# First layer's shared expert in eight steps of two token tiles, the first step inside the norm

**Profile.** One profiled execution on the slowest core, in us unless ns is written; L12 is line 12 of the kernel. 1 busy time (PEld: TensorE's weight loads), 2 busy tenths in 40 slices (PEclk: granted clock), 3 DMA queues, 4 the chain that ended last, 5 costly groups with the idle time before them and its releaser, 6 DMA issues.

```text
span 354.5 us, 6147 instructions
## 1 busy us (share of the span) xinstructions
PE 308.5 (87%) x1598; PEld 244.6 (69%) x1598; DVE 230.3 (65%) x786; ACT 183.2 (52%) x551; POOL 119.0 (34%) x134
## 2 busy tenths in 40 slices
PE   1993757698999999999989529999999999999996
PEld 1783546376876777778867415488888877877875
DVE  4789869847453334333289278358888888777756
ACT  3767638582346455555345710156767557775320
POOL 1123221700315323445032000755554036666500
PEclk9997856998999999999999956589999999999999
DMA  8792000389202211111797200232322012222287
GB/s 252 240 423 118 0 0 2 95 377 350 86 27 77 59 46 45 61 61 59 238 459 297 90 0 0 78 87 75 89 77 77 0 43 92 93 74 91 90 339 256
DMA packets 15313, 44.52 MB, mean 126 GB/s; under 512 B 3120, under 2 KB 9520, under 8 KB 14640
## 3 DMA queue, kind: packets, MB, share of 16 engines
q1 hardware_dynamic: 9200, 30.67, 22.9%
q0 software_dynamic: 4608, 12.59, 11.4%
q10 hardware_dynamic: 1472, 0.87, 0.9%
HBM read 34.68 MB, written 9.44 MB: 124 GB/s over the span
## 4 chain that ended last, share of the span: by engine, by line
PE 72%; DVE 14%; DMA 5%; issue 3%; ACT 2%; SPq 1%; POOL 1%; DVEq 0%; ACTq 0%; POOLq 0%
PE bank L1269 55%; PE bank L1266 12%; DMA space<-results 3%; PE bank L1474 2%; PE bank L1564 2%; DMA space<-in_ctxt 2%; DVE space L847 1%; PE bank L1551 1%; DVE space L900 1%; DVE amq L801 1%; SPq L434 1%; DVE stats L776 1%; DVE topi L939 1%; DVE space L872 1%; DMA results<-space,result_i 1%
## 5 line engine op out<-in xcount | busy, mean ns | idle before, releaser
L1269 PE MATMUL bank<-space 128*128 (+4 forms) x650 | 159.7, 386 | 2.1 <-DVE space L881 0.5
L1269 PEld LDWEIGHTS bank<-space 128*128 128x128 f32 (+1 forms) x650 | 110.5, 186 | 26.4 <-issue 3.8
L481 POOL DMA_INDIRECT space<-ln_rows,token_i x48 | 45.7, 952 | 88.1 <-DVE token_i L1008 46.9
L1266 PE MATMUL bank<-cst,space 128*128 128x128 f32 (+1 forms) x285 | 55.8, 288 | 13.4 <-DMA space<-in_ctxt 7.3
L1126 DVE SCALAR_TENSOR_TENSOR space<-space,keep,bank 128x256 f32 x86 | 41.3, 480 | 39.8 <-PE bank L1269 24.2
L488 POOL DMA_INDIRECT results<-space,result_i x48 | 46.7, 973 | 54.9 <-DVE space L1126 54.3
L1266 PEld LDWEIGHTS bank<-cst,space 128*128 128x128 f32 (+1 forms) x285 | 38.9, 148 | 26.9 <-issue 11.5
L655 ACT ACTIVATE space<-space 128x128 f32<-128x128 f32 x71 | 22.1, 311 | 42.0 <-DVE space L1146 42.0
L1146 DVE TENSOR_SCALAR space<-bank 128x256 f32<-128x256 f32 x71 | 30.2, 425 | 15.5 <-PE bank L1269 12.8
L613 ACT COPY space<-space 128x256 f32 x86 | 35.5, 413 | 0.9 <-ACT space L607 0.7
L661 ACT COPY space<-bank 128x128 f32<-128x128 f32 (+1 forms) x86 | 24.8, 289 | 18.7 <-PE bank L1266 18.3
(11 more groups left out here) (198 smaller groups left out, 391.4 us busy)
## 6 DMA issues: line engine op xcount, KB each, us to landing
space<-in_w SPq DMA_DIRECT2D x1, 6528.0 KB, 20.4
space<-in_w SPq DMA_DIRECT2D x1, 6144.0 KB, 19.4
space<-results SPq DMA_DIRECT2D x8, 512.0 KB, 6.7
space<-in_gu SPq DMA_DIRECT2D x1, 3520.0 KB, 11.5
ln_rows<-ln SPq DMA_DIRECT2D x8, 256.0 KB, 10.9
space<-results SPq DMA_DIRECT2D x8, 256.0 KB, 4.6
space<-in_dn0a SPq DMA_DIRECT2D x1, 1408.0 KB, 14.5
xr<-in_x SPq DMA_DIRECT2D x4, 256.0 KB, 6.0
```

The source lines that it names most:

```text
L481: nc.gpsimd.indirect_dma_start(xg[:, j % RING, :], None, ln_rows[f], bass.IndirectOffsetOnAxis(ap=token_i[:, j:j + 1], axis=0)).then_inc(i ...
L1266: return nc.tensor.transpose(dst, src, idn)
L1269: return nc.tensor.matmul(dst, lhsT, rhs, start=start, stop=stop)
```

**Old kernel.**

| | before |
|---|---|
| device time, median of 3 runs | 355.49 us (354.24 to 357.38) |
| the profiled execution's own time | 356.33 us |
| its span in the profile | 354.5 us |
| mean granted TensorE clock | 0.928 of full speed |
| TensorE matmuls busy | 308.5 us (87% of the span) |
| VectorE busy | 230.3 us (65%) |
| ScalarE busy | 183.2 us (52%) |
| GpSimd busy | 119.0 us (34%) |
| share of TensorE in the chain that ended last | 72% |

**Computes.**

```python
def _L0_ffn_ref(x, router_w, wg, wu, wd, sg, su, sd):
    xf = x.reshape(b * t, d)                       # 1024 tokens of 256
    gates = softmax(xf @ router_w.T)
    topv, topi = top_k(gates, 2)
    masked = scatter(topv at topi) / (sum + EPS)
    routed = sum over e of (silu(xf @ wg[e]) * (xf @ wu[e]) @ wd[e]) * masked[:, e]
    shared = silu(xf @ sg) * (xf @ su) @ sd
    return routed + shared

x = x + tanh(g_ffn[0]) * _L0_ffn_ref(layernorm(x), ...)
```

**Modification.** The front has eight steps of one part and one batch (two tiles). A step has four up matmuls into both halves of bank 4 or 5, one Silu of 2 x 128 columns, one product, two transposes into bank 6, one copy and two down matmuls. The first step's up product is issued behind the router of batch 0, inside the norm, and its Silu before the last batch's copy to `lnT`; the norm's warm-up matmuls are kept for the first two batches only. The first layer's logits go to bank 7. VectorE's routing pieces are put at new places among the eight steps, and so are TensorE's.

```diff
-WARM = {1: (8, 4, 4, 2), 2: (1, 1, 1, 1), 3: (3, 3, 3, 0)}
+WARM = {1: (8, 4), 2: (1, 1, 1, 1), 3: (3, 3, 3, 0)}
-        return [(e, t) for e in range(len(self.parts) - 1) for t in range(NT)]
+        return [(e, b) for e in range(len(self.parts) - 1) for b in range(B)]
+        logits_bank = [row_bank, bank[4]]
...
 # ScalarE
-            normalise_and_turn(1)
+            for b in range(B):
+                normalise(1, b)
+                if b:
+                    keep_lnT(1, b - 1)
+            front_silu(F0, 0)
+            keep_lnT(1, B - 1)
             act.wait_ge(r_in, 1)
             nc.scalar.activation(rt[:, 1, :, 0:F0.n], rt[:, 0, :, 0:F0.n], ACT.Exp).then_inc(r_exp, 1)
+            front_keep(F0, 0)
             nc.scalar.preload_act_table(ACT.Silu)
+            front_silu(F0, 1)
+            front_silu(F0, 2)
+            for i in range(1, steps0):
+                front_keep(F0, i)
+                if i + 2 < steps0:
+                    front_silu(F0, i + 2)
+                if i == 6:
+                    keep_tile(F0, 0)
+                    act.wait_ge(pairs_known, 2)
+                    tiles0 = load_tiles(mybir.EngineType.Activation, F0, 0)
                     stage_tile(F0, 0, tiles0)
+                if i == 7:
                     keep_tile(F0, 1)
                     stage_tile(F0, 1, tiles0)
...
 # VectorE
+            front_hidden(F0, 0)
             dve.wait_ge(logits, 1)
...
             choose(F0, score)
+            front_hidden(F0, 1)
+            place_choices(F0)
+            front_hidden(F0, 2)
+            count_pairs(F0)
+            find_places(F0)
+            front_hidden(F0, 3)
+            at_tiles(F0)
+            at_places(F0, 0)
+            at_places(F0, 1)
+            front_hidden(F0, 4)
+            keep_rows(F0)
+            front_hidden(F0, 5)
+            begin_pairs(F0)
+            front_hidden(F0, 6)
+            keep_pairs(F0)
+            add_front(F0, 0, 2)
+            front_hidden(F0, 7)
+            add_front(F0, 1, 2)
+            add_front(F0, 2, 2)
+            dve.wait_ge(hT_psum[0], len(F0.front_steps()))
+            nc.vector.memset(hid[:, :, F0.hidden:], 0.0).then_inc(hid_padded, 1)
+            add_front(F0, 3, 2)
             pairs(F0, 2)
...
 # TensorE
+            def front_up(F, i, up, up_at):
+                e, b = F.front_steps()[i]
+                hidden = F.parts[e]
+                after(pe, h_done[F.f], i - 1)
+                for t in range(TPB):
+                    for c in range(DC):
+                        at, tile = up_at(e) + c * 2 * hidden, P * (TPB * b + t)
+                        ins = mm(bank[4 + i % 2][:, D * t:D * t + 2 * hidden], lnT[:, c, tile:tile + P],
+                                 up[:, at:at + 2 * hidden], c == 0, c == DC - 1)
+                ins.then_inc(gu_ready[F.f], 1)
...
+            def route_and_start(b):
+                router(F0, b)
+                if b == 0:
+                    pe.wait_ge(in_g0, 16 * 3)
+                    clear_sums(0)
+                    front_up(F0, 0, gu0_sb, F0.part_at)
 
-            turned(1, lambda b: router(F0, b))
-            clear_sums()
-            pe.wait_ge(r_in, 1)
-            pe.wait_ge(in_g0, 16 * 3)
+            turned(1, route_and_start)
+            for b in range(1, B):
+                clear_sums(b)
+            front_turn(F0, 0)
+            front_up(F0, 1, gu0_sb, F0.part_at)
+            front_down(F0, 0, down_front)
+            front_up(F0, 2, gu0_sb, F0.part_at)
+            for i in range(1, steps):
+                if i == 1:
                     place_choices(F0)
+                front_turn(F0, i)
+                if i + 2 < steps:
+                    front_up(F0, i + 2, gu0_sb, F0.part_at)
+                if i == 3:
+                    rows_of(F0, 0)
+                    rows_of(F0, 1)
                 if i == 4:
+                    end_pairs(F0)
                 if i == 5:
                     spread_pairs(F0)
+                if i == 6:
                     pe.wait_ge(x_done, X_DONE(0, 0) + 2)
                     turn_tile(F0, 0)
+                if i == 7:
                     pe.wait_ge(x_done, X_DONE(0, 0) + 4)
                     turn_tile(F0, 1)
+                front_down(F0, i, down_front)
             pe.wait_ge(hid_padded, 1)
```

More of the change, by code:

```diff
@@ L269, in program @@
         clip = later(2, 2 * F1.hidden)
-        sil = later(2, F0.hidden)
+        sil = later(2, 2 * P)
         hid = later(2, 2 * P)
@@ L593, in _, with keep_lnT @@
                 nc.scalar.copy(attT[:, b, :, :], bank[4 + b][:].rearrange("p (j s) -> p j s", j=2)).then_inc(attT_ready, 1)
+            def keep_lnT(layer, b):
+                act.wait_ge(lnT_psum, (layer - 1) * B + b + 1)
+                nc.scalar.copy(lnT[:, :, S * b:S * b + S], bank[b][:].rearrange("p (c s) -> p c s", c=DC)).then_inc(lnT_ready, 1)
             def normalise_and_turn(layer):
@@ L600, in normalise_and_turn @@
                     if b >= 1:
-                        act.wait_ge(lnT_psum, (layer - 1) * B + b)
-                        nc.scalar.copy(lnT[:, :, S * (b - 1):S * b],
-                                       bank[b - 1][:].rearrange("p (c s) -> p c s", c=DC)).then_inc(lnT_ready, 1)
+                        keep_lnT(layer, b - 1)
             def keep_tile(F, i):
@@ L614, in stage_tile, with front_silu, front_keep @@
                                xy[:, bass.ds(tiles[s] + D, D)]).then_inc(t_xT[f], 1)
[L616 to L633, removed]
+            def front_silu(F, i):
+                f = F.f
+                hidden = F.parts[F.front_steps()[i][0]]
+                act.wait_ge(gu_ready[f], i + 1)
+                after(act, h_done[f], i - 1)
+                both = bank[4 + i % 2][:].rearrange("p (t w) -> p t w", t=TPB)
+                nc.scalar.activation(sil[:, i % 2, :].rearrange("p (t w) -> p t w", t=TPB)[:, :, 0:hidden],
+                                     both[:, :, 0:hidden], ACT.Silu).then_inc(silu_done[f], 1)
+            def front_keep(F, i):
+                f = F.f
+                hidden = F.parts[F.front_steps()[i][0]]
+                act.wait_ge(hT_psum[f], i + 1)
+                after(act, down_done[f], i - 1)
+                nc.scalar.copy(hT[0:hidden, i % 2, :, :],
+                               hT_bank[0:hidden, 0:TPB * P].rearrange("p (t s) -> p t s", t=TPB)).then_inc(hT_ready[f], 1)
             def pairs(F, tiles=None):
@@ L683, in pairs @@
                                              ).then_inc(scaled_ready[f], 1)
-            normalise_and_turn(1)
+            for b in range(B):
[4 more added lines that the diff above has]
+            keep_lnT(1, B - 1)
             act.wait_ge(r_in, 1)
             nc.scalar.activation(rt[:, 1, :, 0:F0.n], rt[:, 0, :, 0:F0.n], ACT.Exp).then_inc(r_exp, 1)
+            front_keep(F0, 0)
             nc.scalar.preload_act_table(ACT.Silu)
-            tiles0 = {}
-            def beside0(j):
-                if j == 13:
+            front_silu(F0, 1)
+            front_silu(F0, 2)
+            steps0 = len(F0.front_steps())
+            for i in range(1, steps0):
[3 more added lines that the diff above has]
+                if i == 6:
                     keep_tile(F0, 0)
                     act.wait_ge(pairs_known, 2)
-                    tiles0.update(load_tiles(mybir.EngineType.Activation, F0, 0))
-                if j == 14:
+                    tiles0 = load_tiles(mybir.EngineType.Activation, F0, 0)
                     stage_tile(F0, 0, tiles0)
-                if j == 15:
+                if i == 7:
                     keep_tile(F0, 1)
                     stage_tile(F0, 1, tiles0)
-            shared_front(F0, beside0)
             pairs(F0, tiles0)
@@ L1088, in keep_probs, with front_hidden, add_front @@
                 nc.vector.tensor_scalar(prob_g[:, 0:k, :], pr, gate[:, g:g + 1], None, ALU.mult).then_inc(probs_known, 1)
[L1090 to L1111, removed]
+            def front_hidden(F, i):
+                f = F.f
+                hidden = F.parts[F.front_steps()[i][0]]
+                dve.wait_ge(silu_done[f], i + 1)
+                gu = bank[4 + i % 2][:].rearrange("p (t w) -> p t w", t=TPB)
+                nc.vector.tensor_tensor(hid[:, i % 2, :].rearrange("p (t w) -> p t w", t=TPB)[:, :, 0:hidden],
+                                        sil[:, i % 2, :].rearrange("p (t w) -> p t w", t=TPB)[:, :, 0:hidden],
+                                        gu[:, :, hidden:2 * hidden], ALU.mult).then_inc(h_done[f], 1)
+            def add_front(F, b, g):
+                dve.wait_ge(down_done[F.f], len(F.front_steps()) - B + b + 1)
+                for h in range(TPB):
+                    t = TPB * b + h
+                    nc.vector.scalar_tensor_tensor(xr[:, t, :], bank[b][:, D * h:D * h + D], gate[:, g:g + 1],
+                                                   xr[:, t, :], ALU.mult, ALU.add).then_inc(x_done, 1)
             def pairs(F, g):
@@ L1181, in add_last_results @@
```

(66 more changed lines are left out.)

**Forecast.** TensorE was taken to bound the kernel between the first layer's router and pair loop, and in that loop. Terms 2.15 + 1.2 + 1.2 + 0.9 - 1.5 = 4.0 us, off 355.5, gave 351.5 us (348.3 to 355.2).

**Outcome.**

| | before | changed |
|---|---|---|
| device time, median of 15 runs each on the same chip | 356.30 us | 351.74 us |
| span of the profiled execution | 354.5 us | 348.9 us |
| mean granted TensorE clock | 0.928 | 0.941 |
| from the norm's second turn (batch 1) to the pair loop's first up product | 38.44 us | 33.85 us |

A forecast was written before the change was run, and what follows sets the result against it.

The forecast's parts named there:

- The wait of 2.15 us goes: Before the first transpose, TensorE's wait for VectorE's choice of experts is filled by later up products: 2.15 us saved.
- The clock gives back 1.2 us: Right behind that wait, half-speed up products and the step's other matmuls regain full speed: about 1.2 us saved.
- 1.7 us of up products move into the norm, less 0.5 us for later logits: First step's up products replace warm-up matmuls in the norm, delaying logits about 0.5 us: 1.2 us left.
- The drained steps at the end cost 0.9 us less: Last two front steps, bare of up products, wait for ScalarE's copies once instead of twice: about 0.9 us saved.
- A new wait of 1.5 us for the first bank: Before turning the first gathered tile, TensorE waits for VectorE's pair tables and first bank add: about 1.5 us lost.
- The other side, a lower clock in the norm: Less matmul activity lowers the clock in the norm or first paired steps: about 358 us; slower by over 1%, 0.07.

The follow-up runs named there:

- the kernel with the wait of 1.79 us: Against the kernel before: one-tile steps in the change's order, with VectorE's third product also ahead of its reading of the places; 353.53 us, ratio 0.9933.

**Why the prediction was right, and which of its terms were mis-sized.**

The forecast was 351.5 us (348.3 to 355.2), by 4.0 us less than before; the kernel takes 351.74 us, and the medians on one chip differ by 4.56 us. The main cause of the measured outcome is that TensorE no longer stands before VectorE's choice of experts: three paired up products and the first transposes and down products now come ahead of it. That took away a wait of 2.15 us, and with it the low clock that followed, worth 1.64 us in the traces. Real work in place of warm-ups brought another 1.37 us, and one new wait took 1.22 us back. From the norm's second turn to the pair loop's first up product the profiles show 38.44 us before and 33.85 us after.

That the forecast lies only 0.24 us off is partly luck. It was reckoned from 355.5 us for the kernel before, whose median of 15 runs is 356.3 us, and of the gain it was 0.56 us short.

- **The wait of 2.15 us goes.** Right: the trace after has none there. The prediction had the second and third steps' up products fill the time; the first step's transposes and down product stand there too (0.22 and 0.86 us). It didn't name what lets the third up product and these go ahead: VectorE's first product, which empties the bank, ahead of the logits. With that product behind the choice again, and with it the TensorE work that waits for it, TensorE waited 2.50 us, the low clock came back, and the kernel took 356.58 us, as before the change.
- **The clock gives back 1.2 us.** Right in kind, too small. With the wait of the kernel before filled by matmuls on zeros, nothing useful moved, the kernel took 353.88 us, 2.3 us less than before (0.9 to 2.8 by its interval), and the stretch was 1.64 us shorter with the clock at full speed (2.4 GHz), where before it was 0.75 from 82 to 84 us, 0.50 (1.2 GHz) to 86 and 0.89 to 88. What the prediction left out is mainly the down product ahead of its slow up product, 0.85 us against 0.43. The Trainium skill ("TensorE: Matmul & The Clock Gate", Part 1) says that "the default state is throttled, and activity releases the throttle"; the run with the zeros agrees. The kernel of paired steps alone (begun behind the norm, VectorE's first product behind the choice) shows the other side: its clock was 0.69 from 76 to 78 us and 0.50 from 78 to 80, though TensorE had been busy without a break from 72 us on, so a filled wait is no promise.
- **1.7 us of up products move into the norm, less 0.5 us for later logits.** The size was about right: 1.37 us of warm-ups came off TensorE, and the logits came 0.65 us later (VectorE's first reduction is 6.98 us behind the second turn, and was 6.33). But it isn't a gain by itself, as the sum had it. With the early start kept and VectorE's first product behind the choice, the stretch was 38.27 us, no shorter than the 38.44 of before: the early start pays only because its bank can be emptied before the choice.
- **The drained steps at the end cost 0.9 us less.** This term was mis-sized: it is about 0.4 us. The rows of the kernel before have two down products with no up product ahead of them, at 106.37 and 107.54. Each takes 0.70 us in the chain against 0.43 in a full step, and TensorE waits 0.36 and 0.14 us ahead of them for ScalarE's copies, together 1.04 us; in the second of these waits the transposes of a gathered tile already filled part of the gap. The changed kernel pays 0.35 us of wait and 1.13 us against 0.86 once, 0.62 us. TensorE's short idle time ahead of the loop itself, for which no other engine is named, fell from 0.35 to 0.16 us besides.

```profile
106.37 0.70 PE bank L1474 x2
...
107.54 0.70 PE bank L1474 x2
```

```profile
87.94 0.86 PE bank L1487 x4
...
102.80 1.13 PE bank L1487 x4
```

- **A new wait of 1.5 us for the first bank.** Right, and 1.22 us. With that bank added ahead of the tables it went, the stretch was 0.94 us shorter and the kernel took 350.46 us.
- **The sum.** 2.15 + 1.64 + 1.37 + 0.42 + 0.19 - 1.22 = 4.55 us of the 4.59 measured, each term read from one trace. The prediction's too large end term and its too small clock term offset each other.
- **The other side, a lower clock in the norm.** It didn't come: the granted clock was 1.00 over the whole stretch.

What the prediction didn't ask is whether pairs are needed. The new order in one-tile steps took 353.5 to 353.7 us, with a wait of 0.95 us for the choice and another of 1.37 or 1.79 us for a product of VectorE. One-tile steps as such aren't what stalls: in the kernel before with its wait filled, at full clock, they passed the same routing pieces without a wait for VectorE, because two products were ready when the choice ended. The new order spends these two ahead of the choice, and then VectorE's next products stand behind pieces of its routing that are longer than one step of 1.4 us. In the changed kernel such a group of pieces takes 1.9 us (84.47 to 86.36), less than a paired step of 2.8 us. So much is read from the traces; but in the kernel with the wait of 1.79 us the product that was missing could have been made 3.3 us earlier, ahead of the pieces. Whether one-tile steps with two products there come near 351.74 us is open.

The Trainium skill ("PSUM — Partial Sum Buffer", Specifications) gives a bank 512 float32 values a partition; two tiles' up products of 256 fill one. The rows of the changed kernel agree: eight matmul records of 128x256 stand in a step, on one bank, where four stood. So the pair doubles what TensorE can have in store without another bank, and the wait of 0.95 us for the choice, which the one-tile kernels keep, is gone.

**What to carry to other kernels.**

When an engine waits for a long chain on another, look at what holds back its next piece of work: it can be one small consumer that sits behind that chain in program order (here one product of 0.42 us; with it and the work that hangs on it ahead of the choice the kernel took 4.8 us less, the clock included). Work pulled ahead of a wait is spent, so look next at what the other engine puts between its following products: either the step covers it, or the product goes ahead of it. Put a result that others wait for ahead of tables that nobody needs yet. Price a gap on TensorE with the clock behind it: here 1.64 us on top of 2.15.

**What the runs showed of the hardware.**

The clock's fall can cost nearly as much as the wait ahead of it: up products took 1.71 us a tile (3.66 us for two) behind waits of 2.15 and 2.50 us, against 0.87 (1.89). It wasn't the wait alone that decided: behind waits of 0.95 and 1.37 us it fell in one kernel, behind 0.95 and 1.79 us it did not in the next, and with the paired steps alone it was at 0.50 from 78 to 80 us, though TensorE was busy throughout from 72 to 80; the waits nearest before (1.4 and 1.0 us, for the norm) are also in the kernels whose clock stayed up. Each of these is one trace. What sets the moment stays open.
